# Near gather and scores in one PSUM bank, far rows added by an identity product

## What was changed

TensorE's head scores now go into the same PSUM bank as the near gather of their group, on top of the near tiles' own 50 score columns; a bank is kept for each of two groups. The bank is opened by the clearing product, and no later product starts it anew. A new product with the f32 identity adds the score columns of the two tiles that GpSimd fetched. VectorE reduces straight from the bank, and its addition and the tile `x_sum` are gone. ScalarE copies 65 columns of each near tile in place of 115. The transposed probabilities get two banks in place of one. TensorE does the scores after the transpositions, not before them; the wait for the fetched rows moves from the weighted sums to the new product.

```diff
@@ -119,7 +119,7 @@
     steps(n, LAG, lambda u: tuple(u < lag for lag in LAGS))
 
 
-PER_GROUP = 3
+PER_GROUP = 2
 
 
 def gnn_kernel(nc, x, src, dst, typ, relT, fc_w, fc_b, w_ih, w_hh, h_col, h_mat, b_ih, b_hh, out):
@@ -1403,7 +1403,6 @@
                 hot_t = sbh("hot_t", [P, 2, KT, 2, P], BF16)
                 hot_near = sbh("hot_near", [P, 2, GW + GW_B, P])
                 lower = sbh("lower", [P, 4, GE], BF16)
-                x_sum = sbh("x_sum", [P, KT, R])
                 s_raw = sbh("s_raw", [P, 2, KT])
                 score = sbh("score", [P, 2, KT])
                 masked, prob_t, prob = (sbh(n, [P, 2, GE]) for n in ("masked", "prob_t", "prob"))
@@ -1411,10 +1410,10 @@
                 m_new = sbh("m_new", [P, 2])
                 alpha = sbh("alpha", [P, 4])
                 block_sum = sbh("block_sum", [P, 2, C + 1])
-                ps_t = psh("ps_t", [P, 512])
                 ps_x = psh("ps_x", [P, 2, 512])
                 ps_s = psh("ps_s", [P, 2, GE])
-                ps_p = psh("ps_p", [P, GE])
+                ps_p = psh("ps_p", [P, 2, GE])
+                per_tile = [ps_x[:, q, 0:KT * TW].rearrange("p (k w) -> p k w", k=KT) for q in range(2)]
                 ps_g = psh("ps_g", [P, 2, 512])
                 (hot_t_rdy, lower_rdy, x_rdy, score_rdy, s_spread, masked_rdy, exp_rdy, p_turned,
                  prob_rdy, summed, added, near_rdy, gathered, kept, dvh) = map(semh, (
@@ -1499,9 +1498,10 @@
                         sweeps = sweeps_of(pe)
 
                         def gather(g, u, p, first, first_late):
-                            wait(pe, kept, g)
+                            wait(pe, kept, g - 1)
                             pe.sem_inc(tick, 1)
-                            pe.matmul(ps_t[:, 0:1], lhsT=zero_t[:], rhs=zero_t[:, 0:1], start=True, stop=True,
+                            wait(pe, score_rdy, g - 1)
+                            pe.matmul(per_tile[p][:, 0, 0:1], lhsT=zero_t[:], rhs=zero_t[:, 0:1], start=True, stop=True,
                                       skip_group_check=True)
                             with pe.bass.Fori(0, sweeps, 1, engines=(pe.engine,)) as w:
                                 parts = [(0, 0, GW, first + w * GW)]
@@ -1512,7 +1512,7 @@
                                         at, 0, NBW - width, skip_runtime_bounds_check_because=
                                         "the first block is held so low that the last sweep ends in the table"))
                                     for b in range(width):
-                                        mm = pe.matmul(ps_t[:, k * TW:(k + 1) * TW], lhsT=hot_near[:, p, at0 + b, :],
+                                        mm = pe.matmul(per_tile[p][:, k, :], lhsT=hot_near[:, p, at0 + b, :],
                                                        rhs=tab[:, ds(at + b, 1), 0:TW].rearrange("p a c -> p (a c)"),
                                                        start=False, stop=(b == width - 1), skip_group_check=True)
                                 mm.then_inc(gathered, 1)
@@ -1527,26 +1527,29 @@
 
                         def turn_prob(g, p):
                             wait(pe, exp_rdy, g + 1)
-                            wait(pe, prob_rdy, g)
+                            wait(pe, prob_rdy, g - 1)
                             for k in range(KT):
-                                mm = pe.transpose(ps_p[:, k * P:(k + 1) * P], prob_t[:, p, k * P:(k + 1) * P],
+                                mm = pe.transpose(ps_p[:, p, k * P:(k + 1) * P], prob_t[:, p, k * P:(k + 1) * P],
                                                   ident_f[:])
                             mm.then_inc(p_turned, 1)
 
                         def scores(g, p, u, bb):
                             wait(pe, hot_t_rdy, g + 1)
-                            wait(pe, score_rdy, g - 1)
+                            wait(pe, kept, g + 1)
                             for k in range(KT):
-                                pe.matmul(ps_x[:, p, k * R:(k + 1) * R], lhsT=hot_t[:, p, k, 1, :], rhs=far_type[:],
-                                          start=True, stop=False)
+                                pe.matmul(per_tile[p][:, k, SC:SC + R], lhsT=hot_t[:, p, k, 1, :], rhs=far_type[:],
+                                          start=False, stop=False, skip_group_check=True)
                                 for j in range(3):
-                                    mm = pe.matmul(ps_x[:, p, k * R:(k + 1) * R], lhsT=hot_t[:, p, k, 0, :],
+                                    pe.matmul(per_tile[p][:, k, SC:SC + R], lhsT=hot_t[:, p, k, 0, :],
                                               rhs=a_split[:, ds(bb, 1), j, :].rearrange("p a r -> p (a r)"),
-                                              start=False, stop=(j == 2))
-                            mm.then_inc(x_rdy, 1)
+                                              start=False, stop=(j == 2), skip_group_check=True)
+
+                        def tails(g, p, u):
+                            wait(pe, landed[u], (g - u) * ((KT - NEAR) * 2) + (KT - NEAR) * 16)
+                            pe.matmul(per_tile[p][:, NEAR:KT, SC:SC + R], lhsT=ident_f[:], rhs=rows[:, u, NEAR:KT, SC:SC + R],
+                                      start=False, stop=True, skip_group_check=True).then_inc(x_rdy, 1)
 
                         def sums(g, p, u):
-                            wait(pe, landed[u], (g - u) * ((KT - NEAR) * 2) + (KT - NEAR) * 16)
                             wait(pe, prob_rdy, g + 1)
                             wait(pe, added, g - 1)
                             for k in range(KT):
@@ -1557,12 +1560,13 @@
                         def body(i, u, stages, number):
                             if stages[7]:
                                 sums(i - 7, (u - 7) % 2, (u - 7) % 8)
-                            if stages[2]:
-                                scores(i - 2, u % 2, (u - 2) % 8, number(1))
                             if stages[4]:
                                 spread(i - 4, u % 2)
                             if stages[6]:
                                 turn_prob(i - 6, u % 2)
+                            if stages[2]:
+                                scores(i - 2, u % 2, (u - 2) % 8, number(1))
+                                tails(i - 2, u % 2, (u - 2) % 8)
                             if stages[1]:
                                 gather(i - 1, (u - 1) % 8, (u - 1) % 2, number(0), number(2))
                         pe.sem_inc(gathered, 2)
@@ -1576,7 +1580,7 @@
                                 g, q = i - 6, u % 2
                                 wait(act, p_turned, g + 1)
                                 wait(act, summed, g - 1)
-                                act.activation(prob[:, q, :], ps_p[:], ACT.Copy).then_inc(prob_rdy, 1)
+                                act.activation(prob[:, q, :], ps_p[:, q, :], ACT.Copy).then_inc(prob_rdy, 1)
                             if stages[5]:
                                 g, q = i - 5, (u - 5) % 2
                                 wait(act, masked_rdy, g + 1)
@@ -1595,8 +1599,7 @@
                             if z:
                                 g, v = i - 1, (u - 1) % 8
                                 act.wait_ge(gathered, act_sweeps * g + (act_sweeps + 2))
-                                n = NEAR
-                                act.activation(rows[:, v, 0:n, 0:TW], ps_t[:, 0:n * TW].rearrange("p (k w) -> p k w", k=n), ACT.Copy
+                                act.activation(rows[:, v, 0:NEAR, 0:C + 1], per_tile[(u - 1) % 2][:, 0:NEAR, 0:C + 1], ACT.Copy
                                                ).then_inc(kept, 1)
                                 wait(act, lo_in[(u - 1) % 2], rows_in(i - 1, u - 1))
                                 wait(act, masked_rdy, i - 4)
@@ -1624,17 +1627,6 @@
                                 wait(dve, masked_rdy, g)
                                 link.mark(dve.tensor_tensor(m_old[:, p:p + 1], m_new[:, 1 - p:2 - p], m_cap[:, ds(g, 1)], ALU.max))
                                 old_at = link.base + link.n
-                            if stages[3]:
-                                g, q = i - 3, (u - 3) % 2
-                                wait(dve, kept, g + 1)
-                                v = (u - 3) % 8
-                                wait(dve, landed[v], (g - v) * ((KT - NEAR) * 2) + (KT - NEAR) * 16)
-                                wait(dve, x_rdy, g + 1)
-                                link.mark(dve.tensor_tensor(x_sum[:], ps_x[:, q, 0:KT * R].rearrange("p (k r) -> p k r", k=KT),
-                                                            rows[:, (u - 3) % 8, :, SC:SC + R], ALU.add))
-                                sum_at = link.base + link.n
-                            if stages[5]:
-                                g, p = i - 5, (u - 5) % 2
                                 wait(dve, lower_rdy, g + 1)
                                 wait(dve, s_spread, g + 1)
```

(5 more changed lines are left out.)

## What the kernel has to compute

```
head, tail = src, dst
rel_e = relation_emb[edge_type]
def agg(emb):
    a_input = concatenate([emb[head], emb[tail]], -1)
    h = a_input @ fc_w.T + fc_b
    e = sum(h * rel_e, -1)
    e = where(e > 0, e, 0.2 * e)
    m = segment_max(e, head)
    ex = exp(e - m[head])
    w = ex / segment_sum(ex, head)[head]
    return segment_sum(emb[tail] * w[:, None], head) + emb
# two hops: emb = agg(emb); emb = emb / max(|emb|, eps)
```

## Where the time went without the edit

| what | value |
|---|---|
| time, median of 3 runs | 5285.29 us (5284.44 to 5287.04) |
| span of the profiled execution | 5900.9 us |
| mean granted TensorE clock over that span | 0.846 |
| TensorE matmul busy | 4518.9 us (77%) |
| TensorE weight load busy | 3713.5 us (63%) |
| VectorE busy | 3763.9 us (64%) |
| ScalarE busy | 2406.1 us (41%) |
| GpSimd busy | 2851.1 us (48%) |

### One profiled run, no edit

The page is one execution under the profiler, slowest core; times in us unless marked ns, Lnnn a source line. Parts: engine busy times, 40 slices in busy tenths (PEclk is TensorE's granted clock), DMA queues, the critical chain, the costliest instruction groups (busy, mean ns, idle before and its releaser), DMA issues. The chain is left out here.

```text
span 5900.9 us, 199689 instructions
## 1 busy us (share of the span) xinstructions
PE 4518.9 (77%) x53517; PEld 3713.5 (63%) x53518; DVE 3763.9 (64%) x11123; ACT 2406.1 (41%) x5659; POOL 2851.1 (48%) x2835
## 2 busy tenths in 40 slices
PE   3666666199999999996799999999974666666664
PEld 0001111098899898986798989999973555555553
DVE  8984887377777777777577777777773333333334
ACT  6201000066666666664466666666650111111111
POOL 0155666245555555552455555555532555555553
PEclk7668887599999999998899999999985766666666
DMA  7999999355555555553555555555531222222221
GB/s 284 404 413 410 413 415 415 109 146 144 145 150 145 145 150 146 144 149 69 143 150 147 146 148 147 148 147 149 147 84 42 50 50 50 50 49 51 50 50 39
DMA packets 489464, 949.05 MB, mean 161 GB/s; under 512 B 146548, under 2 KB 295693, under 8 KB 440209
## 3 DMA queue, kind: packets, MB, share of 16 engines
q1 hardware_dynamic: 397953, 799.51, 41.9%
q0 software_dynamic: 90336, 147.90, 11.2%
q10 hardware_dynamic: 1072, 0.31, 0.0%
HBM read 930.99 MB, written 14.32 MB: 160 GB/s over the span
## 5 line engine op out<-in xcount | busy, mean ns | idle before, releaser
L1486 POOL DMA_INDIRECT rows<-tab_d,stage_idx x1632 | 1611.4, 987 | 1620.2 <-PE ps_p L1532 592.7
L1515 PE MATMUL ps_t<-tab,hot_near 128*128 x8160 | 1146.7, 287 | 55.8 <-issue 27.4
L1868 POOL DMA_INDIRECT tab<-y_d,stage_src x768 | 727.7, 947 | 735.3 <-PE ps_all L1909 276.2
L1515 PEld LDWEIGHTS ps_t<-tab,hot_near 128*128 128x128 f32 x8160 | 1006.5, 193 | 105.5 <-issue 91.5
L1553 PE MATMUL ps_g<-rows,prob 128*128 128x65 f32 x6528 | 846.6, 273 | 171.1 <-issue 97.0
L1553 PEld LDWEIGHTS ps_g<-rows,prob 128*128 128x128 f32 x6528 | 793.8, 192 | 209.6 <-issue 165.7
L595 PE MATMUL ps_gate<-ring,h_sb 128*1 128x512 f32 x3072 | 561.2, 815 | 381.0 <-DMA ring<-w_ih 174.2
L1960 DVE TENSOR_SCALAR to_node<-wins_list,row_all 128x384 bf16<-128x384 bf16 x864 | 262.5, 324 | 865.4 <-remote 440.9
L1579 ACT ACTIVATE prob<-ps_p 128x512 f32<-128x512 f32 x816 | 486.9, 597 | 798.4 <-PE ps_p L1532 653.6
L1669 DVE TENSOR_SCALAR hot_near<-arena,node_code 128x640 f32<-128x640 bf16 x816 | 463.6, 568 | 400.8 <-PE ps_t L1515 254.3
L2022 ACT ACTIVATE arena<-ps_all 128x384 bf16<-128x384 f32 x432 | 211.7, 490 | 1172.3 <-PE ps_all L1896 531.3
(11 more groups left out here) (456 smaller groups left out, 6896.0 us busy)
## 6 DMA issues: line engine op xcount, KB each, us to landing
arena<-lo_d SPq DMA_DIRECT2D x816, 256.0 KB
ring<-w_ih SPq DMA_DIRECT2D x192, 1024.0 KB
ring<-w_hh SPq DMA_DIRECT2D x192, 1024.0 KB
arena<-code_d SPq DMA_DIRECT2D x816, 160.0 KB
arena<-list_lo_d SPq DMA_DIRECT2D x216, 128.0 KB
rows<-tab_d,stage_idx POOLq DMA_INDIRECT x1632
tab<-y_d,stage_src POOLq DMA_INDIRECT x768
rec_d<-arena,row_all POOLq DMA_INDIRECT x294
```

Source lines behind the costliest of these rows:

```text
L1486: pool.indirect_dma_start(out=rows[:, h * 4 + g, k, :], out_offset=None, in_=tab_d[hop], in_offset=bass.IndirectOffsetOnAxis(ap=stage_idx[ ...
L1515: mm = pe.matmul(ps_t[:, k * TW:(k + 1) * TW], lhsT=hot_near[:, p, at0 + b, :], rhs=tab[:, ds(at + b, 1), 0:TW].rearrange("p a c -> p (a c)"),
L1868: pool.indirect_dma_start(out=rows[:, g, k].rearrange("p j c -> p (j c)"), out_offset=None, in_=y_d, in_offset=bass.IndirectOffsetOnAxis(a ...
```

## Timing with the edit

The edit cost 6.7% of the run time.

The changed kernel took 5638.7 us (median of 4 runs, 5636.1 to 5643.8) against 5285.4 us before: 1.067 times the time, 95% interval 1.066 to 1.068. It is 353 us slower.

What follows compares the result with a forecast made beforehand. TensorE was taken as nearly but not always the pace-setter of the hops: 3.64 us cycle plus issue and waits gives 3.85 to 3.9 us a group against 3.81; over 816 groups 33 to 73 us, taken as 65: 5350 us, range 5250 to 5445.

Steps and rivals of the forecast that it cites:

- The price of the product: On TensorE in the hops: one added f32 product of 100 columns, two passes of 0.135 us, some 0.25 us a group.
- TensorE loses some 0.4 us a group to waiting: In the first hop a group takes 3.81 us, TensorE's shortest cycle 3.39 us; the rest, some 0.4 us, is waiting.
- the shortest cycle: TensorE in the first hop, from one clearing product to the next: 3.39 us, becoming 3.64 us with the new product.
- The upper bound that the prediction gave: Over 816 groups of the hops: if nothing of the product is absorbed, 816 x 0.25 = 204 us.
- the new order costs nothing: TensorE's scores placed after the transpositions: the prediction gave this order no term of its own in the group's time.
- the second probability bank: Transposed probabilities in the hops: buys nothing, since the sums ahead of the transposes already wait for the same copy.
- the gather's wait for the score: TensorE's gather in the hops: this wait is met more than 1 us early.
- the relief of VectorE would not shorten the path: VectorE in the hops: its 367 ns addition a group goes, but it is not the busiest engine, though it sometimes lags.
- The way to the other side: In the hops: late VectorE and ScalarE cause nearly all TensorE's 0.4 us loss; relieved, 3.75 us a group, 5236 us; chance of faster 0.24.

## Review

### Why the prediction was wrong

It forecast 5350 us, within 5250 to 5445, for a kernel that took 5638.7 us.

The main cause: TensorE sets the pace of the hops, with its weight loads busy 96% of the time, and the change gives it more to do and a worse order to do it in. It relieves VectorE (0.3 us a group) and ScalarE (0.07 us), which were not the limit. The change lengthened the hops from 2974.5 to 3325.3 us, 0.43 us for each of 816 groups, and that is the whole loss of 353 us.

By the mean times of the stages, these 0.43 us are:

- 0.198 us, the identity product itself (162 us in all).
- 0.057 us, the score transposes: 0.383 us before, when they stood right behind the short bf16 products of the scores, and 0.440 us now, behind f32 products (47 us). Product and this together, added alone to the old kernel, made it 182 us slower.
- 0.046 us of idle ahead of the gather and 0.128 us in it and at the turn of the loop behind it (142 us together). The second comes from the order: with the scores moved next to the gather and nothing else changed, the old kernel took 5479.2 us, 193 us more than its 5285.4 us, and the time from its gather to the sums grew by 0.165 us. Ahead of the gather it grew by 0.003 us only, so the 0.046 us there need something more of the change than the order; no run shows what, but they are gone in both runs of the changed kernel with another order (0.12 us). The scores are 16 pairs of weight load and product at 25 ns a pair. Ahead of the gather TensorE's sequencer computes the addresses of the table blocks; it used to be 0.85 us ahead of the array there, hidden behind eight f32 transposes, and is 0.41 us ahead now. Between the fourth and the fifth pass of each gather, where the second address is needed, the array stood 0.094 us longer (206 against 112 ns). The rest of the 0.128 us lies at the turn of the loop. With the four f32 transposes of the probabilities put back between the scores and the gather the lead was 0.61 us, that distance 112 ns again, the time ahead of the gather and the time from it to the sums back near their old means (0.124 and 1.281 us, before 0.126 and 1.258). The changed kernel became only 62 us faster by it, as the scores then took 0.066 us longer: they must wait for ScalarE's copy of the gather, with which they share a bank, and their own address arithmetic comes late.

The Trainium skill says, in "Perfetto Trace Analysis", Sequencer Loop, that a sequencer reads the next instruction, pushes it into a queue if it is one for the engine, and executes control instructions itself. The trace agrees, with register instructions of 32 to 135 ns each among the pushes, and shows the price once the queued work ahead is only 0.4 us long.

Added to the old kernel one by one, the product cost 182 us and the order 193 us, about as much as each other; the two sum to 375 us, and the whole change, with its relief of VectorE and ScalarE, cost 353 us. Taken out of the changed kernel the product gives back far less: 5601.1 us, 38 us less. Its 0.198 us are saved, but the time from the clearing product to the gather rises from 0.172 to 0.315 us (means), 816 x 0.143 = 117 us. The lead of the sequencer is 0.28 us there, against 0.43 us in the old kernel in the new order, which has no product either and no such gap (103 ns). So the missing product alone doesn't explain it: the wait for the fetched rows, which the product had carried, was left on the sequencer as an instruction of its own, and the changed kernel has other waits as well. No run takes these apart.

Point by point:

- The price of the product, "some 0.25 us a group": the number came out, as alone it lengthened the cycle from 3.380 to 3.630 us, but with luck. It was worked out from two passes of 0.135 us, a tenth of a row whose modelled end lies behind the last pass; the gather's passes follow each other at 0.112 us, and the product's two took 0.195 us. The other 0.055 us are the score transposes, which the prediction did not price.
- That TensorE loses some 0.4 us a group to waiting, of which the product would fill the better part: this step failed. It rested on a profiled execution with a span of 5900.9 us, while the kernel's time is 5285 us. The difference between span and time had to warn: in a profile whose span is the time, a group takes 900 / 256 = 3.52 us, not 3.81 us, and the 3.39 us that the prediction took for the shortest cycle is about the usual one (3.38 us). Not 0.4 but 0.14 us a group is left beyond it. Most of that is one wait of about 0.9 us a turn of eight groups, at which only some 20 us of the product's 204 us could be hidden. The upper bound that the prediction gave, 204 us if nothing is absorbed, was nearly the truth for the product.
- That the new order costs nothing: a term put at nothing without a reason, and worth 193 us when taken alone. The prediction looked only at semaphores (the second probability bank, the gather's wait for the score). None of these became a wait of TensorE's in the changed kernel; the second bank has no run of its own.
- That the relief of VectorE would not shorten the path: right as far as the waits show, though no run took the addition away alone. VectorE waited 0.57 us a group for each of two results of TensorE in the changed kernel (131.1 and 130.7 us in 228 groups).
- The way to the other side, that VectorE and ScalarE cause nearly all of TensorE's loss: wrong, by the same profile. They cause no named wait of TensorE's in the second one.

The Trainium skill advises, in "Perfetto Trace Analysis", Identifying the Most-Contended Engine, to judge how near TensorE is to its limit by MFU, which sets its useful arithmetic against the peak, and by the busy share of its weight loads, and not by that of its matmuls, which are pipelined. Here that share was 90% in the profile used (809.9 of 900 us) and 96% in the one whose span is the time (863.6 us).

### What to carry to other kernels

Compare the span of a profile with the timed execution before reading waits from it: here the span was 616 us longer, part of that was idle time of TensorE's that the timed kernel does not have, and a forecast was built on filling it. On the engine that sets the pace an added instruction costs nearly its full time (here 182 of 204 us), so work goes from that engine to idle ones and not the other way. And its order of work is priced like work: keep long-running instructions, not a burst of short ones, ahead of a part whose addresses its sequencer must compute.

### What the runs showed that was not expected

- Register arithmetic on TensorE's sequencer is free or costs up to 0.24 us a group depending on what is queued ahead of it: with a lead of 0.61 us or more (four kernels) the gather had no gap, with 0.43 us or less (three kernels) it had one of 94 ns in its middle. With 0.41 us (the changed kernel) 20 ns came ahead of it too, and with 0.28 us (the changed kernel without its product) about 147 ns (256 against 109 ns).
- The four f32 transposes of the scores take 383 ns behind bf16 products and 438 to 441 ns behind f32 products.
- Sharing a PSUM bank between the gather and the scores did not slow either's passes, but tied the scores to ScalarE's copy: put where they had stood, they took 0.43 us longer a group (923 against 495 ns) and the kernel 5859.8 us, as TensorE's sequencer computed their addresses only after it had passed the wait.
